# Down products of the routed tokens in three rounded passes instead of one full-width product

## The diff under test

The activations after the turn are kept as a rounded half and a rest (`act_t_hi`, `act_t_lo`), and so are the down weights (`w_down_hi`, `w_down_lo`); the down product of a slot tile is three rounded passes. The high weights lie where the staging buffers of the head were, the low ones overwrite `w_down` in four pieces late in the head and at the start of the slot phase, and experts 5 to 15 are loaded again for the dense tail. The gathers lose their own buffers: they land in `xn`, the buffers of the normalized rows, and in half of the gate's buffer. Block 1 is combined a tile at a time, every second pair; block 3 is routed four pairs earlier. The gate's two buffers become one of four parts, and two routing buffers share memory.

```diff
+G_USES = [7, 7, 6, 4]
+CUT_EARLY = {17: (5, 10), 18: (10, 16), 19: (0, 2)}
+CUT_LATE = (2, 5)
+CUTS = 4
-ROOT_AT = {1: 7, 2: 6}
+ROOT_AT = {1: 7, 2: 4}
-FIRST, SECOND, THIRD = 2, 13, 14
-COMBINE = {1: (47, 50, 54, 57), 2: (61, 64, 68, 71), 3: (3, 6, 8, 11)}
+FIRST, SECOND, THIRD = 2, 13, 10
+COMBINE_ONE = (41, 43, 45, 47, 49, 51, 53, 55)
+COMBINE = {2: (57, 61, 65, 69), 3: (3, 6, 8, 11)}
...
-        gathered = sb("gathered", [P, G_RING, TOP_K, D], F32)
+        w_down_hi = sb("w_down_hi", [P, E, D], F32R)
+        w_down_lo = w_down.bitcast(F32R)
+        places = [xn[:, i // 2, i % 2 * TOP_K:(i % 2 + 1) * TOP_K, :] for i in range(4)]
+        third_place = gated[:, 2:4, :].rearrange("p a (k d) -> p (a k) d", k=2)
...
+            def reload_down(i):
+                if i == 0:
+                    sp.wait_ge(y_ready, N)
+                es = slice(*reload_parts[i])
+                sp.dma_start(w_down[:, es, :], w2[es].rearrange("e p d -> p e d")).then_inc(w_down_reloaded[i], 16)
...
+                pool.wait_ge(scattered[3 if b > 1 else 2], 16 * BT * TOP_K * (nth + 1))
                 for i in range(BT):
-                    t = (b - 1) * BT + i
-                    if t >= G_RING:
-                        pool.wait_ge(combined, TOP_K * (t - G_RING + 1 + (t + 1) % 2))
+                    slot, place = place_of(b, i)
+                    if b == 1 and i >= 3:
+                        pool.wait_ge(combined, combined_at(1, i - 3))
+                    elif b == 2 and i < 4:
+                        pool.wait_ge(combined, combined_at(1, 6 + i % 2))
+                    elif b > 1:
+                        pool.wait_ge(combined, combined_at(b, i - 4) if i >= 4 else combined_at(b - 1, i + 4))
...
+            def cut_down(e, first, end):           # ScalarE
+                if e == min(CUT_EARLY):
+                    act.wait_ge(w_lo_ready, WGROUPS)
+                act.wait_ge(o_ready, 2 * (e - 1))
+                act.activation(w_down_hi[:, first:end, :], w_down[:, first:end, :], ACT.Copy).then_inc(w_down_hi_ready, 1)
...
+            def cut_act(n):                        # VectorE, after gate(n + 1)
+                dve.wait_ge(act_t_hi_ready, n + 1)
+                w = tiles_of(n) * P
+                dve.tensor_tensor(act_t_lo[:, n % 2, 0:w], at_ps[:, 0:w], act_t_hi[:, n % 2, 0:w].bitcast(F32),
+                                  ALU.subtract).then_inc(act_t_lo_ready, 1)
+
+            def cut_down(nth_cut, first, end):     # VectorE
+                dve.wait_ge(w_down_hi_ready, nth_cut)
+                dve.tensor_tensor(w_down_lo[:, first:end, :], w_down[:, first:end, :], w_down_hi[:, first:end, :].bitcast(F32),
+                                  ALU.subtract).then_inc(w_down_lo_ready, 1)
...
             def down(n, of):                       # TensorE
-                pe.wait_ge(act_t_ready, n + 1)
+                pe.wait_ge(act_t_lo_ready, n + 1)
...
                 for j in range(tiles_of(n)):
-                    ins = pe.matmul(y_ps[:, n % 2, j, :], act_t[:, n % 2, j * P:(j + 1) * P],
-                                    w_down[:, bass.ds(of[j], 1), :].rearrange("p a d -> p (a d)"), start=True, stop=True)
+                    a_hi, a_lo = (t[:, n % 2, j * P:(j + 1) * P] for t in (act_t_hi, act_t_lo))
+                    hi, lo = (t[:, bass.ds(of[j], 1), :].rearrange("p a d -> p (a d)") for t in (w_down_hi, w_down_lo))
+                    ins = three_passes(pe, y_ps[:, n % 2, j, :], a_hi, a_lo, hi, lo, True, True)
```

More of the change, by code:

```diff
@@ L281, in ffn @@
         index = sb("index", [P, BLOCKS, BT, TOP_K], U32)
-        passed = sb("passed", [P, SLOT_TILES, E], F32)
+        compared = sb("compared", [P, SLOT_TILES * E], F32)
+        passed = compared[:, :].rearrange("p (j e) -> p j e", e=E)
         expert_f = sb("expert_f", [P, SLOT_TILES], F32)
         expert_of = sb("expert_of", [P, 2, SLOT_TILES], I32)
-        same = sb("same", [P, BT, TOP_K, E], F32)
+        same = compared[:, 0:BT * TOP_K * E].rearrange("p (i k e) -> p i k e", i=BT, k=TOP_K)
         weight = sb("weight", [P, BLOCKS, BT, TOP_K], F32)
@@ L290, in ffn @@
         xs_lo = sb("xs_lo", [P, 2, 2 * D], F32R)
-        silu = sb("silu", [P, 2, CHUNK], F32)
-        act_f = sb("act_f", [P, 2, CHUNK], F32)
-        act_t = sb("act_t", [P, 2, 2 * P], F32)
+        gated = sb("gated", [P, 4, CHUNK], F32)
+        act_t_hi = sb("act_t_hi", [P, 2, 2 * P], F32R)
+        act_t_lo = sb("act_t_lo", [P, 2, 2 * P], F32R)
         y = sb("y", [P, Y_RING, 2, D], F32)
@@ L349, in ffn @@
         act_turned = sem("act_turned")
-        act_t_ready = sem("act_t_ready")
+        act_t_hi_ready = sem("act_t_hi_ready")
+        act_t_lo_ready = sem("act_t_lo_ready")
+        w_down_hi_ready = sem("w_down_hi_ready")
+        w_down_lo_ready = sem("w_down_lo_ready")
+        w_down_reloaded = [sem(f"w_down_reloaded{i}") for i in range(3)]
         y_ready = sem("y_ready")
@@ L385, in logits_at, with place_of, gathers_at, combined_at @@
             return f_ps[:, 2 * P:3 * P] if b else y_ps[:, 0, 0, 0:P]
+        def place_of(b, i):
+            if b == 1:
+                return i % 3, (places[0], places[1], third_place)[i % 3]
+            return i % 4, places[i % 4]
+        def gathers_at(b, i):
+            slot = place_of(b, i)[0]
+            before = [(c, j) for c in range(1, b + 1) for j in range(BT) if (c, j) <= (b, i)]
+            uses = len([1 for c, j in before if place_of(c, j)[0] == slot])
+            return 16 * TOP_K * (nth * G_USES[slot] + uses)
+        def combined_at(b, i):
+            if b == 1:
+                return TOP_K * (i + 1)
+            return TOP_K * ((b - 1) * BT + i // 2 * 2 + 2)
+        reload_parts = [(HEAD % E, 8), (8, 12), (12, 16)]
         @block.sync
@@ L457, in _ @@
                     load_slots(n + XS_RING)
+                if n == N - 1:
+                    reload_down(0)
                 store_slots(n)
+            reload_down(1)
+            reload_down(2)
             if out is not None:
@@ L514, in gather @@
                     pool.wait_ge(y_stored[r], 16 * stores)
+                pool.wait_ge(scattered[3 if b > 1 else 2], 16 * BT * TOP_K * (nth + 1))
                 for i in range(BT):
-                    t = (b - 1) * BT + i
-                    if t >= G_RING:
-                        pool.wait_ge(combined, TOP_K * (t - G_RING + 1 + (t + 1) % 2))
+                    slot, place = place_of(b, i)
[5 more added lines that the diff above has]
+                        pool.wait_ge(combined, combined_at(b, i - 4) if i >= 4 else combined_at(b - 1, i + 4))
                     for k in range(TOP_K):
-                        pool.indirect_dma_start(gathered[:, t % G_RING, k, :], None, ys_dram[b],
+                        pool.indirect_dma_start(place[:, k, :], None, ys_dram[b],
                                                 bass.IndirectOffsetOnAxis(index[:, b, i, k:k + 1], 0),
                                                 bounds_check=SLOT_TILES * P - 1, oob_is_err=False
-                                                ).then_inc(row_gathered[t % G_RING], 16)
+                                                ).then_inc(row_gathered[slot], 16)
             if x_in is not None:
@@ L536, in _ @@
             pool.wait_ge(u_ready, E)
+            pool.wait_ge(act_ready, 2)
             for b in range(1, BLOCKS):
@@ L603, in gate @@
                 t = tiles_of(n)
-                act.activation(silu[:, n % 2, 0:t * INTER].rearrange("p (j i) -> p j i", j=t),
+                at = n % 2 * 2 * INTER
+                act.activation(gated[:, 0, at:at + t * INTER].rearrange("p (j i) -> p j i", j=t),
                                gu_ps[:, n % 2, 0:t, 0:INTER], ACT.Silu).then_inc(silu_ready, 1)
@@ L611, in copy_act @@
                 w = tiles_of(n) * P
-                act.activation(act_t[:, n % 2, 0:w], at_ps[:, 0:w], ACT.Copy).then_inc(act_t_ready, 1)
+                act.activation(act_t_hi[:, n % 2, 0:w], at_ps[:, 0:w], ACT.Copy).then_inc(act_t_hi_ready, 1)
             def copy_y(n):
@@ L627, in dense_gate @@
                     act.wait_ge(dense_act_ready, k - 1)
-                act.activation(silu[:, k % 2, :], xt_ps[:, k % 2, :], ACT.Silu).then_inc(dense_silu_ready, 1)
+                act.activation(gated[:, k % 2 * 2, :], xt_ps[:, k % 2, :], ACT.Silu).then_inc(dense_silu_ready, 1)
+            def cut_down(e, first, end):
[3 more added lines that the diff above has]
+                act.activation(w_down_hi[:, first:end, :], w_down[:, first:end, :], ACT.Copy).then_inc(w_down_hi_ready, 1)
             for i in range(BT):
@@ L652, in _ @@
                     cut_weights(2 + e)
+                if e in CUT_EARLY:
+                    cut_down(e, *CUT_EARLY[e])
             for n in range(-2, N + 1):
@@ L655, in _ @@
                     cut_slots(n + 2)
+                if n == -2:
+                    cut_down(HEAD + 1, *CUT_LATE)
                 for b, o in slot_offsets(n):
@@ L659, in _ @@
```

(55 more changed lines are left out.)

## The computation

```python
x = x + 0.5 * ffn(layernorm(x), gate_w, w1, w3, w2)
x = x + attn(layernorm(x), WQ, bQ, WK, bK, WV, bV, WO, bO)
x = x + 0.5 * ffn(layernorm(x), gate_w, w1, w3, w2)

def ffn(x, gate_w, w1, w3, w2):          # cut
    probs = softmax(x @ gate_w.T)
    topk_w, topk_idx = top_k(probs, 4)   # and topk_w / sum(topk_w)
    act = silu(x @ w1[e]) * (x @ w3[e])  # 256 -> 128, each expert e
    expert_out = act @ w2[e]             # 128 -> 256, the down product
    return sum of expert_out * score of e
```

## Where the time went without the edit

| | |
|---|---|
| time, median of 3 runs | 1548.91 us (1546.71 to 1551.55) |
| the profiled execution: its own time / its span | 1546.45 us / 1543.9 us |
| mean granted TensorE clock | 0.961 |
| busy: TensorE / its weight loads | 1403.4 us (91%) / 951.4 us (62%) |
| busy: VectorE | 1030.4 us (67%) |
| busy: ScalarE | 775.7 us (50%) |
| busy: GpSimd | 641.6 us (42%) |
| down products of the slot tiles (line 1033) | 155.3 us busy, 564 records of 398 ns |
| one of the three passes of the slot tiles (line 201) | 170.7 us busy, 564 records of 303 ns |

### Its profile

The page is one execution under the profiler, slowest core; times in us unless marked ns, Lnnn a source line. Parts: engine busy times, 40 slices in busy tenths (PEclk is TensorE's granted clock), DMA queues, the critical chain, the costliest instruction groups (busy, mean ns, idle before and its releaser), DMA issues. The chain is left out here.

```text
span 1543.9 us, 30240 instructions
## 1 busy us (share of the span) xinstructions
PE 1403.4 (91%) x9668; PEld 951.4 (62%) x9668; DVE 1030.4 (67%) x2784; ACT 775.7 (50%) x1317; POOL 641.6 (42%) x679
## 2 busy tenths in 40 slices
PE   4899999999978769999999999999698999999997
PEld 4777888888856622333333333333277888888886
DVE  5665636465788768888788788786167564444667
ACT  4412666555225524676566566567451245655530
POOL 3371342776645460222222222223235407077665
PEclk9999999999989967999999999999789999999999
DMA  7651566887325920353334343200131228488873
GB/s 257 206 225 63 177 203 194 265 255 234 109 62 167 240 86 1 54 70 45 43 43 64 45 60 43 42 3 2 43 104 66 96 82 249 151 261 254 248 232 109
DMA packets 159211, 198.94 MB, mean 129 GB/s; under 512 B 18180, under 2 KB 132440, under 8 KB 159064
## 3 DMA queue, kind: packets, MB, share of 16 engines
q1 hardware_dynamic: 140632, 146.67, 36.3%
q0 software_dynamic: 18432, 50.36, 10.4%
HBM read 105.21 MB, written 91.49 MB: 127 GB/s over the span
## 5 line engine op out<-in xcount | busy, mean ns | idle before, releaser
L1629 ACT ACTIVATE attn_prob<-attn_b_ps 128x1024 f32<-128x1024 f32 (+3 forms) x352 | 303.7, 870 | 204.1 <-PE attn_b_ps L1835 202.8
L506 POOL DMA_INDIRECT xs_dram<-ffn_xn,ffn_index x192 | 190.1, 990 | 244.9 <-DVE ffn_index L783 188.6
L1815 PE MATMUL attn_a_ps<-k_rows,q_rows 96*128 96x512 bf16 (+3 forms) x768 | 246.3, 349 | 23.7 <-DVEq L1667 7.3
L520 POOL DMA_INDIRECT ffn_gathered<-ys_dram,ffn_index x192 | 196.6, 1024 | 85.0 <-issue 54.9
L1680 DVE CUSTOM_DVE_ANT_0 attn_scored<-attn_a_ps,mask_wide 128x384 bf16<-128x384 f32 (+2 forms) x384 | 202.8, 556 | 42.8 <-PE attn_a_ps L1815 36.7
L1569 POOL TENSOR_SCALAR_AFFINE_SELECT attn_prob<-attn_prob 128x512 f32<-128x512 f32 x128 | 81.1, 635 | 347.8 <-ACT attn_prob L1629 345.5
L827 DVE TENSOR_TENSOR ffn_xs_lo<-ffn_xt_ps,ffn_xs_hi 128x512 fp32r<-128x512 f32 x144 | 97.8, 679 | 155.9 <-ACT ffn_xs_hi L597 155.2
L1685 DVE TENSOR_REDUCE attn_max_a<-attn_a_ps 128x1 f32<-128x512 f32 (+1 forms) x272 | 180.7, 688 | 29.1 <-PE attn_a_ps L1815 24.4
L1859 PE MATMUL attn_o_ps<-attn_prob,attn_v_now 128*17 128x256 f32 (+1 forms) x2560 | 188.2, 367 | 0.0
L1835 PE MATMUL attn_b_ps<-q_rows,k_rows 98*128 98x512 bf16 (+3 forms) x768 | 187.1, 332 | 0.3 <-ACT attn_prob L1629 0.3
L1815 PEld LDWEIGHTS attn_a_ps<-k_rows,q_rows 96*128 96x128 bf16 x768 | 69.5, 98 | 190.0 <-DVE attn_max_a L1685 70.4
(11 more groups left out here) (212 smaller groups left out, 2673.8 us busy)
## 6 DMA issues: line engine op xcount, KB each, us to landing
ffn_xs<-xs_dram SPq DMA_DIRECT2D x138, 256.0 KB, 3.5
ys_dram<-ffn_y SPq DMA_DIRECT2D x138, 256.0 KB, 2.7
xs_dram<-ffn_y SPq DMA_DIRECT2D x16, 768.0 KB, 11.2
qk_parts<-proj_cut SPq DMA_DIRECT2D x32, 384.0 KB, 3.1
k_rows<-qk_parts SPq DMA_DIRECT2D x96, 128.0 KB, 4.7
q_rows<-qk_parts SPq DMA_DIRECT2D x96, 128.0 KB, 7.2
ffn_w_stage<-in_L_ffn_w_dram SPq DMA_DIRECT2D x64, 128.0 KB, 2.5
x_res<-in_L_attn_x_dram SPq DMA_DIRECT2D x4, 1024.0 KB, 8.1
```

The costliest lines, as they stand in the source:

```text
L506: pool.indirect_dma_start(xs_dram[(b + 1) % 2], bass.IndirectOffsetOnAxis(index[:, b, i, k:k + 1], 0), xn[:, b % 2, i, :], None, bounds_ch ...
L520: pool.indirect_dma_start(gathered[:, t % G_RING, k, :], None, ys_dram[b], bass.IndirectOffsetOnAxis(index[:, b, i, k:k + 1], 0), bounds_c ...
L1629: act.activation(prob[PROB[kt]][:, h:h + heads, prob_at(kt, kt * P):prob_at(kt, S)], b_ps[:, slot, :].rearrange("p (h t) -> p h t", h=head ...
L1815: ins = pe.matmul(a_ps[:, bank, i * keys:end], q_rows[q][0:SROWS, h0 + i, qt * P:(qt + 1) * P], k_rows[q][0:SROWS, h0 + i, first:first + k ...
```

## Expected

TensorE was taken to bound the slot phase of both layers: 20 us saved less some 12 to 14 us of costs, about 8 us gained. Forecast 1541 us, 8 chances in 10 between 1529 and 1553.

## Measured

New time over old: 1.0335, so slower.

| | before | after |
|---|---|---|
| time, median | 1547.81 us (1541.77 to 1551.55, 4 runs) | 1601.42 us (1588.95 to 1604.36, 4 runs) |
| ratio, 95% interval | | 1.0335 (1.0271 to 1.0399) |
| span of the profiled execution | 1543.9 us | 1602.6 us |
| slot phase, first to last turn of the activations, layer 1 / layer 2 | 229.9 / 229.2 us | 258.4 / 252.4 us |
| median distance between such turns, layer 1 | 3.13 us | 3.39 us |

The kernel became slower by 3.35%. The profiled execution after is the slowest of its four, so the spans lie a little further apart than the medians (53.6 us).

A forecast was written before the change was run, and what follows sets the result against it.

The forecast's parts named there:

- the first one: Slot phase of both layers: TensorE sets the pace, 67.75 us busy of 70, so shortening its work shortens the phase.
- The saving of the passes: Slot tiles' down product: six rounded passes take 0.72 us against 0.86 us a pair, about 20 us saved in all.
- VectorE's subtraction: Low part of each pair's activations: some 0.42 us x 144 = 60 us of added VectorE work, hidden in plain iterations.
- The forecast of VectorE as the price: Slot iterations combining twice in a row, or with routing: next activations late, costing 4 to 5 us on each layer.
- The gathers: GpSimd in the slot phase: a tile's gathers take 5.2 us, just the time of two pairs, with little to spare.
- the forecast way to the other side: Last thirty pairs, both layers: VectorE and GpSimd set the pace, 0.3 us more each, near 1556 us; slower given 0.20.
- The splitting of the weights: End of the dense head: about 4.5 us each more on ScalarE and VectorE, perhaps 2 us a layer seen.

## Afterwards

### Why the prediction was wrong

The prediction said 1541 us, a gain of 8 us; the kernel took 1601.42 us, 3.35% more than before (interval 2.71 to 3.99%).

**The main cause is TensorE's instruction stream.** For each pair of slot tiles TensorE reads two expert numbers from memory into registers and works out from them the address of each weight tile. With three passes put into the kernel before, and nothing else, it was 30.7 us slower (ratio 1.0200, 1.0168 to 1.0232) and its slot phases 27.1 us longer. With the full-width product put back into the changed kernel, these phases lost 24.4 us. Both ways half of the 51.7 us by which the two slot phases grew is the three passes themselves, which were meant to save. When the changed kernel read the expert numbers only once, and so also worked out the addresses once, a plain pair took 2.80 us instead of 3.39 and the loss was gone (ratio 1.0012, 0.9988 to 1.0036).

The step that failed is the first one: "Everything that shortens TensorE's work in a pair of slot tiles therefore shortens the phase, as long as no other engine takes over." In plain pairs no other engine took over. TensorE's busy time, 67.75 of 70 us, did not show that the stream that feeds it was nearly as long as a pair already: reading every number a second time in the kernel before cost 0.70 us a number, almost in full. The change then took a little work from the array and put four matmuls and two address instructions more into each pair.

The length of the stream can be estimated from the trace. A reading with its range check takes 0.65 us to the start of what follows (median), an address instruction about 0.12 us, and so does each of a pair's four waits. Two readings, ten address instructions and four waits are then about 3.0 us, against 3.13 us for a plain pair before. With twelve address instructions they are about 3.2 us, against 3.39 us after: some 0.2 us more, where 0.26 us were measured. With the readings kept, but the addresses worked out once a layer, the stream is about 1.8 us, and a pair took the 2.80 us of the array.

The Trainium skill, "Perfetto Trace Analysis", section "Sequencer Loop", says that an engine's sequencer pushes engine instructions into a queue and executes control instructions itself. The trace agrees: the loads, range checks and address instructions have records of their own, and the turn of the activations starts when the second range check is done. The Trainium skill, "DMA: Bandwidth & Descriptors", section "Latency and other measured facts", puts the floor of a `tensor_load` at about 600 ns. The records of the loads here are shorter, 303 ns in the median and 295 ns at the least, and the measurement decides.

**The saving of the passes**: 0.07 us a tile was forecast, 20 us in all. From the first down product to the next turn of rows a pair took 0.95 us in the median before and 0.81 us after, so on the array it was about right. The six passes took more than the 0.72 us forecast for them, and the full-width product more than the 0.86 us of the one pair that was read. The stream did not let the saving through.

**VectorE's subtraction**: it takes 422 ns, as forecast (0.42). It hides in plain pairs, as said: with it in place, but the expert numbers read once, such a pair took 2.80 us. The forecast of VectorE as the price, 4 to 5 us a layer where routing and combining fall together, was not the larger cost. The pairs with routing did cost, 13.2 us in both layers more than with the three passes alone, but most of that (9.5 us) was ScalarE, which the prediction did not name: its copy of the turned activations had been moved ahead of the routing work. With the copy put back behind that work, pairs 13 to 21 took 36.0 instead of 42.3 us in layer 1 and 38.2 instead of 41.3 in layer 2.

**The gathers**: the prediction had GpSimd issue a tile's four gathers in 5.2 us, "just the time of two pairs", which left "little to spare". A pair was taken as 2.6 us there and in VectorE's share, but a plain pair before took 3.13 us, so there was more room than said. It still ran out once a layer. The combine of block 2 after the change, on VectorE:

```profile
367.30 0.47 DVE L892 SCALAR_TENSOR_TENSOR x_res<-ffn_xn,ffn_weight,x_res 128x256 f32<-128x256 f32 x1
...
372.99 1.27 DVE L892 SCALAR_TENSOR_TENSOR x_res<-ffn_xn,ffn_weight,x_res 128x256 f32<-128x256 f32 x3 [5.22 <-DMA ffn_xn<-ys_dram,ffn_index]
```

The second tile's gather was late, and the pair around it took 8.31 us; in layer 2 it took 7.55. This is read from the trace and was not isolated by a run. Nor was the forecast way to the other side, VectorE and GpSimd slowing the last thirty pairs to 1556 us. The time went that way in sign alone, by another mechanism.

**The splitting of the weights**: 2 us a layer were feared. From the first gate or up product of the dense head to the first turn of the slot phase it was 127.0 us after and 129.1 before in layer 1, 125.4 and 126.5 in layer 2, so nothing of it is seen there.

The sum, with the kernel before with three passes alone as the measure: of 51.7 us in the slot phases 27.1 are the three passes. Pairs 13 to 21 take 13.2 us more than in that run, of which putting ScalarE's copy back gave 9.5. Pairs 57 to 59, around the late gathers, take 9.0 us more, and 2.4 us are left over. Of the 7 us between the spans that lie outside these phases, 5 are in the attention, whose work did not change: 557.5 us after, 552.3 before, and 552.8 to 561.8 in the other runs, so that this is no effect of the change that stands out from their spread.

### What to carry to other kernels

A busy TensorE with its weights addressed through registers has two limits, the array and its own instruction stream, and only the first is in the busy time. Before cutting a matmul into more, shorter ones, look for small unexplained gaps behind register reads, add up from start to start the register loads, address instructions and waits of one round, and set the sum beside the time of the round; one run with a doubled reading tells how much room is left. Moving one instruction ahead in an engine's order can make that engine wait for work that in turn waits for what now stands behind it.

### What the runs showed of the hardware that was not expected

A stall of TensorE costs more than its length. With the expert numbers read once, TensorE was held up around 306 us, first by rows that had not yet come from DRAM and then by VectorE's low halves of them:

```profile
306.45 0.65 PE L1088 MATMUL ffn_xt_ps<-ident,ffn_xs 128*128 128x128 f32 x4 [1.02 <-DMA ffn_xs<-xs_dram]
308.26 0.39 PE L206 MATMUL ffn_gu_ps<-ffn_w_hi,ffn_xs_hi 128*128 x1 [1.15 <-DVE ffn_xs_lo L898]
```

Stretches of that run (us; busy of PE, PEld, DVE, ACT, POOL; granted clock, DMA share, GB/s):

```profile
300.00:306.00 6.00, 5.44 (x47) 5.23 (x45) 4.21 (x11) 4.27 (x11) 4.78 (x5) 1.00 0.85 252
306.00:308.00 2.00, 0.65 (x4) 0.42 (x4) 1.82 (x9) 0.67 (x2) 1.46 (x2) 1.00 0.94 247
308.00:312.00 4.00, 3.74 (x18) 3.74 (x19) 1.88 (x7) 0.55 (x2) 3.01 (x4) 0.57 0.75 256
312.00:316.00 4.00, 4.00 (x37) 4.00 (x36) 3.42 (x9) 2.65 (x6) 3.07 (x3) 1.00 0.63 159
```

After 2 us in which TensorE was 0.65 us busy, the granted clock of the next 4 us was 0.57, mostly the 1.2 GHz level, and half as many matmuls fit as in the 4 us after that. This is a part, not sized here, of why that run only drew level with the kernel before although its plain pairs were a tenth shorter: its pairs 13 to 21 and 57 to 59 were longer too.
